# Two gated cross-attention blocks: the maxima's round trip through memory is issued by GpSimd between the two operations of the split

## The chip, the cores and the metric

The kernel runs on one core of a Trainium2 chip. The metric is the device time of one execution in microseconds. The engines are TensorE (PE), VectorE (DVE), ScalarE (ACT), GpSimd (POOL) and SyncE (SP), each with its own instruction stream; they meet at semaphores. SPq is SyncE's queue, in which transfers are issued.

## What is computed

Input x is 8 images of 128 x 256 and a context of the same shape. Four stages follow each other: a masked cross-attention over the 128 channels as 16 heads of 8, a quantised feed-forward part, a causal attention with 16 heads of 16, and a mixture of 8 experts. Only the first is touched:

```python
q = jnp.einsum('oc,bct->bot', Wq, target) + bq[None, :, None]
k = jnp.einsum('oc,bcs->bos', Wk, source) + bk[None, :, None]
v = jnp.einsum('oc,bcs->bos', Wv, source) + bv[None, :, None]
dot = jnp.einsum('bhdt,bhds->bhts', q, k) / math.sqrt(HEAD_DIM)
mask = target_mask[:, :, :, None] * source_mask[:, :, None, :]
dot = mask * dot - (1.0 - mask) * NEG
amap = jax.nn.softmax(dot, axis=-1) * mask
out = jnp.einsum('bhts,bhds->bhdt', amap, v)
```

with 256 positions on both sides, and x = x + tanh(g) * out.

## The kernel before

The first attention goes through the images in steps i = 0 to 11; a step has 8 places u, and several images are in flight in each step. For image b:

- In step b TensorE projects q and k (L1081, L1089), ScalarE copies them to nat (L526, L530) and takes the upper bf16 part (L535). GpSimd's split(b) takes the rest, rest = nat - upper (L404), ScalarE takes the middle part of it (L539), and GpSimd takes the lower part, parts = rest - middle (L406). The three parts stand in parts.
- SyncE stores them to memory (L310, qk_rows) and loads them back stacked, six rows for each channel of a head plus two free rows (L327, L328), to qst and kst. Five stacks are in rotation (NSTACK), so the stack of image b is read from step b + 2 on.
- In step b + 2 TensorE computes the scores for the maxima (L1121) and VectorE reduces each to the maxima of its rows (L761), 16 times a step. VectorE then splits the maxima in two bf16 parts (L768, L770).
- In step b + 3, at place 1, TensorE turns the maxima (L1138, turn_maxima), and ScalarE copies them to mrows (L555). They go to memory (L335, tensor maxima) and come back to the two free rows of qst for each half of the partitions (L343, two transfers). At place 6 of the same step TensorE begins the scores again, less the maxima (L1153), with one wait for both transfers (m_stacked). ScalarE takes the exponentials (L548), TensorE weighs v with them (L1182) from step b + 4 on.
- In step b + 3 GpSimd also adds the bias to v and spreads it (spread_v, L416, L425), and in step b + 5 it gates and scales the output and adds it to x (attn_out, L433 to L440), with VectorE's reciprocal of the sums (L777) of the swapped sums (L1199) in between. VectorE takes the statistics of that x in the third row maximum of the step after (L740).

The places are fixed by constants: FIRST = 3 * NP + 6 = 30 places after the start of step b for the scores less the maxima, MAXIMA_PLACE = 1 for the turning.

SyncE's stream issues in each step, in this order: store_maxima(i - 3), load_maxima(i - 3), store_masks(i), store_parts(i), load_stacks(i), and in some steps a load for later: the gate mask in step 3 (1 MB), w1f in step 4 (1 MB), w2f in step 5 (1 MB), the rest in step 6. Both transfers of the maxima stand behind waits, for mrows and for the store's landing, and everything behind waits with them. In steps 9 and 10 VectorE quantises the weights w1f and w2f (L796 to L800), and in steps 10 and 11 x (L817, L821).

GpSimd's stream issues in each step: split(i), the root of a variance (rstd_of, L395, L396), spread_v(i - 3), attn_out(i - 5). It issues no transfers.

Of the kernel before, what the change touches and what calls it, by code (L numbers as in the profile page):

```python
# [6 lines left out]
def gated_cross_attention_blocks(nc, x_in, ctx_in, mask_rows, mask_cols, g_xattn, g_ffn,  # L7
# [12 lines left out]
    NB, T, F = x_in.shape  # L20
# [58 lines left out]
    with stack:  # L79
# [185 lines left out]
        def _(sp):  # L265
# [63 lines left out]

            def store_maxima(b):  # L330

                sp.wait_ge(S["m_rows"], b + 1)
                if b:
                    sp.wait_ge(S["m_stacked"], 32 * b)
                sp.dma_start(maxima.rearrange("l e (a t) -> (l e a) t", a=NP), mrows[:, :, :].rearrange("k a t -> k (a t)"))\  # L335
                    .then_inc(S["m_stored"], 16)

            def load_maxima(b):

                sp.wait_ge(S["m_stored"], 16 * (b + 1))  # L340
                sp.wait_ge(S["s_ps"], 16 * (b + 1))
                for e in range(2):
                    sp.dma_start(qst[64 * e + NT:64 * e + SLOTS, b % NSTACK].rearrange("p a f -> p (a f)"), maxima[:, e, :])\  # L343
                        .then_inc(S["m_stacked"], 16)

            for i in range(NB + 3):
                if i >= 3:
                    store_maxima(i - 3)
                    load_maxima(i - 3)
                if i < NB:  # L350
# [32 lines left out]
        def _(pool):  # L383
# [14 lines left out]

            def split(b):

                pool.wait_ge(S["hi_ready"], b + 1)
                if b:
                    pool.wait_ge(S["split_ready"], b)
                pool.tensor_tensor(both(rest), both(nat), hi_parts[b % 2], ALU.subtract).then_inc(S["rest_ready"], 1)  # L404
                pool.wait_ge(S["mid_ready"], b + 1)
                pool.tensor_tensor(lo_parts[b % 2], both(rest), mid_parts[b % 2], ALU.subtract)\  # L406
                    .then_inc(S["split_ready"], 1)

            def spread_v(b):
# [39 lines left out]
            link(pool.memset(vaug[:, :, :, D1:D1 + 1], 1.0))  # L449

            for i in range(NB + 6):
                if EARLY <= i < NB:
                    split(i)
                if i >= 6:
                    rstd_of(1, i - 6, "mv1_ready", i - 5, "rstd1")
                if 3 <= i < NB + 3:
                    spread_v(i - 3)
                if 5 <= i < NB + 5:
                    attn_out(i - 5)
# [1018 lines left out]
```

## Time and profile before

| | |
|---|---|
| runs | 361.11 us median of 3 (358.82 to 361.33) |
| profiled execution | 358.89 us, of which span 357.1 us |
| granted TensorE clock | 0.972 of full speed |
| busy | PE 282.1 us (79%), DVE 290.3 (81%), ACT 189.2 (53%), POOL 120.6 (34%) |
| first attention | about 5 to 165 us of the span |
| maxima's store | 8 of 16 KB, from 36.5 to 140.2 us |
| maxima's loads | 16 of 8 KB |

Two engines are busy for four fifths of the span, so waits that both see decide as much as busy time does. All 26.75 MB of transfers of the program go through one queue, SyncE's.

### The profile page before, as it was taken

To read this page: it belongs to the slowest core of one execution; us is meant where nothing else is said; L and a number is where in the kernel's file an instruction comes from. 1 tells how busy PE (TensorE), PEld (TensorE's weight loads), DVE (VectorE), ACT (ScalarE), POOL (GpSimd) and SP (SyncE) were. 2 spreads that over 40 slices of the span, in tenths; PEclk is the share of its full clock that TensorE was granted. 3 is DMA by queue.
4 is the path that set the end of the run, shared out by engine and by line. 5 is a ranking of instruction groups with operands and counts; after the bars stand their busy time and mean duration, and the time that the engine had idled before them with its cause. 6 is when DMAs were issued, how large, how long until landed. Compare 5 with 4: busy or idle time off the path is not lost.

```text
span 357.1 us, 6095 instructions
## 1 busy us (share of the span) xinstructions
PE 282.1 (79%) x2072; PEld 140.4 (39%) x2082; DVE 290.3 (81%) x598; ACT 189.2 (53%) x331; POOL 120.6 (34%) x184
## 2 busy tenths in 40 slices
PE   2459687886787799884776678888898889999994
PEld 1212342333233333331455344455556534444441
DVE  2489778886879999998999597888886497888885
ACT  3401377866878769763454346667666153333332
POOL 2580413357273556655279631223211000000000
PEclk9999999899999999998899889999999999999998
DMA  5697683746755000700000300000000000000000
GB/s 151 192 311 228 171 261 100 237 140 196 235 169 141 5 4 6 237 0 0 3 0 3 117 1 0 2 3 0 2 0 2 2 1 1 15 15 25 22 15 29
DMA packets 34950, 27.14 MB, mean 76 GB/s; under 512 B 3000, under 2 KB 34248, under 8 KB 34664
## 3 DMA queue, kind: packets, MB, share of 16 engines
q1 hardware_dynamic: 34920, 26.75, 24.7%
q8 instruction: 17, 0.28, 0.3%
q14 instruction: 13, 0.11, 0.1%
HBM read 19.27 MB, written 8.20 MB: 77 GB/s over the span
## 4 chain that ended last, share of the span: by engine, by line
PE 36%; DVE 35%; issue 10%; DMA 7%; ACT 5%; SPq 4%; POOL 2%; ACTq 0%; DVEq 0%; POOLq 0%
PE PS L1386 13%; DVE m L761 6%; DMA maxima<-mrows 4%; DVE m L940 3%; PE PS L1121 3%; DVE qst L941 3%; PE PS L1153 3%; PE PS L1304 3%; DVE recip_z L777 2%; PE PS L1182 2%; PE PS L1333 2%; PE PS L1429 2%; DVE amax L898 2%; DVE wide L892 2%; SPq L268 2%
## 5 line engine op out<-in xcount | busy, mean ns | idle before, releaser
L761 DVE TENSOR_REDUCE m<-PS 128x2 f32<-128x512 f32 x128 | 79.9, 680 | 15.5 <-PE PS L1121 15.1
L548 ACT ACTIVATE wide<-PS 128x512 f32<-128x512 f32 x128 | 68.6, 594 | 27.4 <-PE PS L1153 27.1
L1121 PE MATMUL PS<-kst,qst 64*128 64x256 bf16 x256 | 48.8, 311 | 7.0 <-DMA kst<-qk_rows 4.8
L1153 PE MATMUL PS<-qst,kst 64*128 64x256 bf16 x256 | 41.6, 281 | 13.4 <-DVE m L761 6.5
L1182 PE MATMUL PS<-wide,vz 128*32 128x256 f32 x512 | 41.7, 398 | 1.9 <-ACT ozs L570 1.6
L713 ACT ACTIVATE hr<-hr 128x512 f32<-128x512 f32 x32 | 20.2, 630 | 40.1 <-DVE hr L1006 40.1
L1386 PE MATMUL PS<-w1f,xt 128*128 128x512 f32 x64 | 32.8, 594 | 0.0
L1386 PE MATMUL PS<-w2f,xt 128*128 128x512 f32 x64 | 32.7, 592 | 0.0
L1153 PEld LDWEIGHTS PS<-qst,kst 64*128 64x128 bf16 x256 | 16.4, 96 | 40.4 <-ACT wide L548 19.5
L1006 DVE TENSOR_TENSOR hr<-PS,wide 128x512 f32<-128x512 f32 x32 | 22.0, 689 | 9.2 <-PE PS L1386 8.3
L1050 DVE SCALAR_TENSOR_TENSOR acc<-hr,gates,acc 128x256 f32<-128x256 f32 x56 | 26.9, 481 | 1.2
L667 ACT ACTIVATE qst<-qst 128x1024 f32<-128x1024 f32 x16 | 16.9, 1054 | 18.8 <-DVE qst L941 18.8
L940 DVE TENSOR_REDUCE m<-PS 128x8 f32<-128x1024 f32 x16 | 19.5, 1220 | 6.6 <-PE PS L1304 6.6
L1121 PEld LDWEIGHTS PS<-kst,qst 64*128 64x128 bf16 x256 | 17.0, 100 | 18.0 <-DVE m L761 9.8
L395 POOL TENSOR_SCALAR var_eps<-mv 128x1 f32<-128x1 f32 x32 | 8.7, 271 | 44.0 <-DVE mv L741 43.6
L404 POOL TENSOR_TENSOR rest<-nat,parts 128x512 f32<-128x512 f32 x8 | 9.2, 1154 | 40.0 <-ACT parts L535 31.3
L1333 PE MATMUL PS<-ident,qst 128*128 128x128 f32 x128 | 17.8, 285 | 4.5 <-ACT wide L674 4.3
L396 POOL TENSOR_TENSOR rstd<-var_eps,power 128x1 f32<-128x1 f32 x32 | 20.0, 625 | 2.7
L740 DVE BATCH_NORM_STATS2 stats<-xs 128x6 f32<-128x256 f32 x32 | 13.3, 417 | 8.5 <-DMA xs<-in_x 8.1
L941 DVE TENSOR_TENSOR qst<-PS,m 128x1024 f32<-128x1024 f32 x16 | 19.6, 1224 | 0.5
L674 ACT ACTIVATE wide<-PS 128x1024 f32<-128x1024 f32 x16 | 16.4, 1026 | 5.9 <-PE PS L1333 5.9
L1304 PE MATMUL PS<-kst,nat 64*128 64x512 f32 x64 | 19.0, 672 | 0.0
(142 smaller groups left out, 524.1 us busy)
## 6 DMA issues: line engine op xcount, KB each, us to landing
qst<-qk_rows SPq DMA_DIRECT2D x7, 512.0 KB, 4.1
kst<-qk_rows SPq DMA_DIRECT2D x7, 512.0 KB, 5.5
qk_rows<-parts SPq DMA_DIRECT2D x8, 384.0 KB, 2.9
qk_rows<-parts SPq DMA_DIRECT2D x8, 256.0 KB, 3.1
qk_rows<-parts SPq DMA_DIRECT2D x8, 128.0 KB, 3.8
gate_mask<-in_mask_rows SPq DMA_DIRECT2D x1, 1024.0 KB, 7.2
w1f<-in_w_t SPq DMA_DIRECT2D x1, 1024.0 KB, 8.0
w2f<-in_w_t SPq DMA_DIRECT2D x1, 1024.0 KB, 8.5
```

Source lines behind the costliest of these rows:

```text
L548: act.activation(prob[:, u % 4, 2 * F * e:2 * F * (e + 1)], PS[:, RING + n % RING, :], ACT.Exp, scale=SCALE0).then_inc(S["prob_ready"], 1)
L761: dve.tensor_reduce(m32[:, :, e, pr], PS[:, n % RING, :].rearrange("p (w s) -> p w s", w=2), AX.X, ALU.max, negate=True).then_inc(S["s_max ...
L940: link(dve.tensor_reduce(m1[:, b % 2, hf, :], s, AX.X, ALU.max))
L941: dve.tensor_tensor(dif[:, b % 2, hf * NH2:(hf + 1) * NH2, :], s, m1[:, b % 2, hf, :].unsqueeze(2).broadcast_to([P, NH2, P]), ALU.subtract)\
L1006: dve.tensor_tensor(hb[:, n % 2, :], PS[:, n % 4, :], eb[:, 512 * c:512 * (c + 1)], ALU.add)\
L1050: dve.scalar_tensor_tensor(out=acc[:, b % 2, :], in0=h, scalar=g, in1=acc[:, b % 2, :], op0=ALU.mult, op1=ALU.add).then_inc(S["e_acc"], 1)
L1121: mm = pe.matmul(PS[:, n % RING, tt * F:(tt + 1) * F], qst[head, z, pr, tt * P:(tt + 1) * P], kst[head, z, pr, :], start=True, stop=True)
L1153: mm = pe.matmul(PS[:, RING + n % RING, st * F:(st + 1) * F], kst[head, z, pr, st * P:(st + 1) * P], qst[head, z, pr, :], start=True, stop ...
L1182: mm = pe.matmul(PS[32 * j:32 * j + 32, 6, what * F:(what + 1) * F], w[:, c0:c0 + 32], p, start=(g == 0), stop=(g == 7), skip_group_check= ...
L1304: mm = pe.matmul(PS[:, 2 * hf + q, :], qt[rows, b % 2, hf, :], kz[rows, b % 2, hf, :, :].rearrange("p v s -> p (v s)"), start=False, stop= ...
L1333: mm = pe.transpose(PS[:, 4 + h // 4, (h % 4) * P:(h % 4 + 1) * P], dif[:, b % 2, hf * NH2 + h, :], ident[:, :])
L1386: mm = pe.matmul(PS[:, q, :], xt[:, b, c, :], ew[c][:, 2 * q:2 * q + 2, :].rearrange("p e d -> p (e d)"), start=(c == 0), stop=(c == FC - 1))
```

## The change

The two functions that store and load the maxima move from SyncE's stream to GpSimd's, word for word but for the engine. Split is cut in its two operations, so that in each step GpSimd's stream is: rest, store of the maxima, lower part, loads of the maxima, and then as before. SyncE's stream is masks, parts, stacks and late loads only. The semaphores are the same.

```diff
-            def store_maxima(b):
-
-                sp.wait_ge(S["m_rows"], b + 1)
-                if b:
-                    sp.wait_ge(S["m_stacked"], 32 * b)
-                sp.dma_start(maxima.rearrange("l e (a t) -> (l e a) t", a=NP), mrows[:, :, :].rearrange("k a t -> k (a t)"))\
-                    .then_inc(S["m_stored"], 16)
-
-            def load_maxima(b):
-
-                sp.wait_ge(S["m_stored"], 16 * (b + 1))
-                sp.wait_ge(S["s_ps"], 16 * (b + 1))
-                for e in range(2):
-                    sp.dma_start(qst[64 * e + NT:64 * e + SLOTS, b % NSTACK].rearrange("p a f -> p (a f)"), maxima[:, e, :])\
-                        .then_inc(S["m_stacked"], 16)
-
             for i in range(NB + 3):
-                if i >= 3:
-                    store_maxima(i - 3)
-                    load_maxima(i - 3)
                 if i < NB:
                     store_masks(i)
                     store_parts(i)
...
-            def split(b):
+            def split_rest(b):
 
                 pool.wait_ge(S["hi_ready"], b + 1)
                 if b:
                     pool.wait_ge(S["split_ready"], b)
                 pool.tensor_tensor(both(rest), both(nat), hi_parts[b % 2], ALU.subtract).then_inc(S["rest_ready"], 1)
+
+            def split_low(b):
+
                 pool.wait_ge(S["mid_ready"], b + 1)
                 pool.tensor_tensor(lo_parts[b % 2], both(rest), mid_parts[b % 2], ALU.subtract)\
                     .then_inc(S["split_ready"], 1)
...
+            def store_maxima(b):
+
+                pool.wait_ge(S["m_rows"], b + 1)
+                if b:
+                    pool.wait_ge(S["m_stacked"], 32 * b)
+                pool.dma_start(maxima.rearrange("l e (a t) -> (l e a) t", a=NP), mrows[:, :, :].rearrange("k a t -> k (a t)"))\
+                    .then_inc(S["m_stored"], 16)
+
+            def load_maxima(b):
+
+                pool.wait_ge(S["m_stored"], 16 * (b + 1))
+                pool.wait_ge(S["s_ps"], 16 * (b + 1))
+                for e in range(2):
+                    pool.dma_start(qst[64 * e + NT:64 * e + SLOTS, b % NSTACK].rearrange("p a f -> p (a f)"), maxima[:, e, :])\
+                        .then_inc(S["m_stacked"], 16)
+
             for i in range(NB + 6):
                 if EARLY <= i < NB:
-                    split(i)
+                    split_rest(i)
+                if 3 <= i < NB + 3:
+                    store_maxima(i - 3)
+                if EARLY <= i < NB:
+                    split_low(i)
+                if 3 <= i < NB + 3:
+                    load_maxima(i - 3)
```

## Rows read from the trace of the kernel before

**Rows 1.** The page's part 4: the chain that ended last, by line.

```profile
PE PS L1386 13%; DVE m L761 6%; DMA maxima<-mrows 4%; DVE m L940 3%; PE PS L1121 3%; DVE qst L941 3%; PE PS L1153 3%; PE PS L1304 3%; DVE recip_z L777 2%; PE PS L1182 2%; PE PS L1333 2%; PE PS L1429 2%; DVE amax L898 2%; DVE wide L892 2%; SPq L268 2%
```

**Rows 2.** Waits: who waited for whom, us in total, times, longest us.

```profile
POOL attn L438 <- DVE recip_z L777: 7.9, 7, 2.0
...
SPq L343 <- DMA maxima<-mrows: 18.9, 8, 4.3
```

**Rows 3.** SyncE's issues in time: start us, us.

```profile
36.45 0.32 SPq L335 DMA_DIRECT2D maxima<-mrows  x1
...
52.35 0.33 SPq L335 DMA_DIRECT2D maxima<-mrows  x1
54.60 0.53 SPq L343 DMA_DIRECT2D qst<-maxima  x2
...
67.86 0.34 SPq L335 DMA_DIRECT2D maxima<-mrows  x1
...
78.49 1.16 SPq L268 DMA_DIRECT2D w2f<-in_w_t  x1
82.46 0.33 SPq L335 DMA_DIRECT2D maxima<-mrows  x1
87.21 0.54 SPq L343 DMA_DIRECT2D qst<-maxima  x2
...
99.97 0.33 SPq L335 DMA_DIRECT2D maxima<-mrows  x1
...
113.88 0.33 SPq L335 DMA_DIRECT2D maxima<-mrows  x1
...
127.24 0.31 SPq L335 DMA_DIRECT2D maxima<-mrows  x1
128.66 0.52 SPq L343 DMA_DIRECT2D qst<-maxima  x2
140.18 0.31 SPq L335 DMA_DIRECT2D maxima<-mrows  x1
```

**Rows 4.** TensorE in time at the wait for the maxima: [idle before <-releaser].

```profile
42.58 0.39 PE L1153 MATMUL PS<-qst,kst 64*128 64x256 bf16 x1 [1.86 <-DMA qst<-maxima]
...
56.47 0.28 PE L1153 MATMUL PS<-qst,kst 64*128 64x256 bf16 x1 [0.91 <-DMA qst<-maxima]
...
71.34 1.13 PE L1199 MATMUL PS<-ozs,swap_z 128*128 128x256 f32 x4
...
89.04 0.28 PE L1153 MATMUL PS<-qst,kst 64*128 64x256 bf16 x1 [2.17 <-DMA qst<-maxima]
...
104.89 0.28 PE L1153 MATMUL PS<-qst,kst 64*128 64x256 bf16 x1 [0.65 <-DMA qst<-maxima]
...
117.50 1.13 PE L1199 MATMUL PS<-ozs,swap_z 128*128 128x256 f32 x4
...
131.90 1.13 PE L1199 MATMUL PS<-ozs,swap_z 128*128 128x256 f32 x4
...
143.24 1.13 PE L1199 MATMUL PS<-ozs,swap_z 128*128 128x256 f32 x4
```

**Rows 5.** VectorE in time, behind the wait of image 3.

```profile
89.50 0.69 DVE L761 TENSOR_REDUCE m<-PS 128x2 f32<-128x512 f32 x1 [3.04 <-PE PS L1121]
```

**Rows 6.** GpSimd in time: the lower part of step 4, v's spreading in step 6.

```profile
53.88 1.16 POOL L406 TENSOR_TENSOR parts<-rest,parts 128x512 bf16<-128x512 f32 x1 [1.53 <-ACT parts L539]
...
86.79 1.20 POOL L425 TENSOR_SCALAR vz<-vsb,src_mask 128x128 f32<-128x128 f32 x2
```

**Rows 7.** GpSimd and VectorE in time, steps 9 and 10.

```profile
126.19 0.22 POOL L395 TENSOR_SCALAR var_eps<-mv 128x1 f32<-128x1 f32 x1 [3.14 <-DVE mv L741]
...
140.05 1.16 POOL L395 TENSOR_SCALAR var_eps<-mv 128x1 f32<-128x1 f32 x1 [1.50 <-DVE mv L741]
...
139.88 1.25 DVE L796 TENSOR_SCALAR w2f<-w2f,wscale 128x2048 f32<-128x2048 f32 x1
```

More of the change, by code:

```diff
@@ L407, in split @@
                     .then_inc(S["split_ready"], 1)
+            def split(b):
+                split_rest(b)
+                split_low(b)
             def spread_v(b):
```

## The prediction

> **What bounds the kernel now.** First the page's fourth part, the chain that ended last, by line. After the experts' matmuls (13%) and the row maxima (6%), the next longest line is no computation: the store of the maxima, 4% of the span [rows 1]. So this transfer is on the path, and it is the one that the change touches.
>
> Next the waits of SyncE's queue: SyncE stood 18.9 us in front of L343 until the store had landed [rows 2]. Everything behind L343 (the masks, the three stores of the split, the stacks, the big loads) waited with it. The question is whether anybody waits for those. The stacks of image b are stored in step b and first read in step b + 2, a whole step later, 13 to 17.5 us by the stores' starts [rows 3], so I cost SyncE's earlier issues at nothing. Their cover is that step; if it were gone, each would cost up to the hold-up, 2.4 us a step (18.9 / 8).
>
> Third the order in time, SyncE's and TensorE's. TensorE waits for the maxima at place 6 of a step, having turned them at place 1, so five places of its own work lie between. In each step I call S the time from the start of the store to the moment at which TensorE arrives at the wait (the end of the matmuls before it), and T the time from the start of the store to the first matmul behind the wait. TensorE idles T - S where that is positive. From [rows 3, 4]:
> image 0: S = 42.58 - 1.86 - 36.45 = 4.27, T = 6.13, wait 1.86;
> image 1: S = 3.21, T = 4.12, wait 0.91;
> image 2: S = 71.34 + 1.13 - 67.86 = 4.61, no wait;
> image 3: S = 4.41, T = 6.58, wait 2.17;
> image 4: S = 4.27, T = 4.92, wait 0.65;
> image 5: S = 4.75; image 6: S = 5.79; image 7: S = 4.19, no waits.
> The four waits are 5.59 us. That is all that a perfect transfer could give. VectorE has nothing queued then: behind image 3's wait it had idled 3.04 us, the wait and the swap of the sums before it [rows 4, 5]. So a wait at this place is lost in full.
>
> T has two halves. Without bulk traffic the store took 1.42 us from its start to the loads' start (image 6: 127.24 to 128.66), and the loads 1.87 and 1.83 us to the first matmul (54.60 to 56.47, 87.21 to 89.04) [rows 3, 4]. So T is 1.42 + 1.85 = 3.27 us undisturbed. With a 1 MB load issued 3.97 us ahead (78.49) the store of image 3 took 4.75 us [rows 3]. T beyond 3.27 is bulk: 2.86, 0.85, 3.31 and 1.65 us in images 0, 1, 3, 4.
>
> **The change part by part.** Removed: on SyncE, 8 stores, 16 loads and the waits ahead of them. Not on the path by themselves, cost nothing, gain nothing; the traffic of the split and of the stacks moves ahead by 1 to 4 us a step.
>
> Split_rest and split_low: the same two instructions, cost nothing. The store slips between them. In image 1 the store starts at 52.35, when the rest is just done (53.88 less the idle 1.53), and the lower part starts only at 53.88 because it waits for ScalarE [rows 3, 6]. So an issue of up to 1.5 us is hidden there, and GpSimd is free at the moment the rows are ready: the store starts no later than now. The loads come behind the lower part, which ends at 55.0 (53.88 plus its length of 1.16), 2.7 us after the store's start; a store that lands later than that is what ends last.
>
> Added on GpSimd: three issues a step. No row shows GpSimd issuing a transfer. From below an issue costs what it costs SyncE, 0.31 us for the store and 0.53 / 2 = 0.26 for a load [rows 3]; from above, what GpSimd's longest of these instructions costs, 1.16 us [rows 6]. I take 1.0 us, near the upper end, since it is work that GpSimd has to do by its own instructions, not a short command. Then T' = (1.42 - 0.31 + 1.0) + (1.85 - 0.53 + 2 x 1.0) = 2.11 + 3.32 = 5.43 us undisturbed. The two loads' issues follow each other, so three issues count.
> The Trainium skill (DMA: Bandwidth & Descriptors, "Specifications" and "Latency and other measured facts") has GpSimd's descriptors written in software, with about 1 us to the first byte against about 0.6 us from SyncE. By that alone T' would be some 0.4 us more for each of the two halves, about 4.1 us, and the change would be a gain, as in rival three.
>
> Bulk: in images 0 to 4 big transfers are still in flight. Today they add 2.2 us on average (8.67 / 4). From another engine the store need not stand behind them in the same queue, so the addition lies between 0 and 2.2; I take a third, 0.7 us, in images 0 to 4. T' there is 6.13.
>
> Contention with VectorE: image 6's store starts at 127.24, and image 7's at 140.18 inside a VectorE operation on the whole of w2f, 139.88 to 141.13 [rows 3, 7]. GpSimd's one-column operation, 0.22 us at 126.19, took 1.16 us inside the same operation [rows 7], so GpSimd is held. I add 1.2 us in image 6 (one such operation, on w1f), and 1.6 in image 7 (two in a row, of which half should hit); bounds 0 and 2.4 each.
> The Trainium skill (SBUF — State Buffer, the box on the "DVE blocks DMA" trap) says that such an operation keeps GpSimd from writing descriptors. The trace agrees for plain GpSimd work: 1.16 against 0.22 us.
>
> Sum of the new waits T' - S: 1.86, 2.92, 1.52, 1.72, 1.86 in images 0 to 4 = 9.88; image 5 5.43 - 4.75 = 0.68; image 6 6.63 - 5.79 = 0.84; image 7 7.03 - 4.19 = 2.84. Together 14.24 us, less today's 5.59: +8.65 us.
>
> What is behind the issues on GpSimd: rstd, the spreading of v and the gating of the output, 3 us later in a step plus the wait for the store, less what TensorE is later itself. The spreading now ends at 87.99 (86.79 + 1.20), before TensorE leaves the wait at 89.04 [rows 4, 6], and its result is needed only after the two places that follow, in the next step. The gating ends in a wait for the reciprocal, 7.9 us in 7 steps, 1.1 us a step [rows 2], and what follows is read by VectorE in the third maximum of the next step. So I cost it at nothing; without this cover it would be up to 3.0 - 1.1 - 1.2 = 0.7 us a step.
>
> The sum is made against the profiled execution: span 357.1 us, device time 358.89 us, 1.8 us around the span. It lies 2.2 us under the median of 361.11. 358.89 + 8.65 = 367.5, and 369.8 from the median. The runs shown lie on both sides, so I start from 360.0, halfway, here and for the rivals: 368.6, said as 368.5.
>
> **The rivals.**
> One, everything dearer: issues at 1.16 us each, and bulk that still costs its 2.2 us often, so T' = 7. Waits 7 - S: 2.73, 3.79, 2.39, 2.59, 2.73, 2.25, 1.21, 2.81 = 20.5, with VectorE's hold 23.3; +17.7, 378 us. For it: in three of eight steps the transfers of split and stacks now run beside the maxima. Against it: the queue is another.
> Two, it comes out even: an issue at about 0.6 us and no bulk: T' = 4.7, waits 0.43 + 1.49 + 0.09 + 0.29 + 0.43 + 0.51 = 3.2 and 2 of hold, against 5.6; 359.6 us. For it: GpSimd's one-column operations take 0.22 us, so it can be short. Against it: three issues in series.
> Three, on the other side, faster: the store and loads no longer queue behind bulk. With issues as on SyncE T' is 3.27 and only 0.06 us of wait is left in image 1; with issues of 0.5 us T' is 3.94 and it is 0.73. So 4.9 to 5.5 us saved, 355 us, if VectorE's hold costs nothing. It decides where T' is under 4.5 (waits then 0.23 + 1.29 + 0.09 + 0.23 + 0.31 = 2.2, a gain of 3.4 us, about 1%). For it: 4.75 against 1.42 us for the same store. The Trainium skill (DMA: Bandwidth & Descriptors, "Queues, rings and completion order") has each of the 16 engines take turns between the queues, by which a store on its own queue would not wait out a megabyte ahead of it.
> Four, GpSimd becomes the bound: v or the gated output comes late, in addition to the forecast, 0.7 to 1.5 us in some five steps: 374 us. Against it the slack above.
>
> **How the numbers follow.** Forecast 0.50 (363 to 373 by itself: issue of 0.8 to 1.1 us, hold 0 to 4.8), rival one 0.12, two 0.19, three 0.14, four 0.05. A measurement of this kernel can tell about 1% (3.6 us) from no change. Faster by more: rival three, less its weaker part, 0.13. Within 1%: rival two and a little of its neighbours, 0.21. Slower: 0.66. The range of 8 in 10 leaves out the better half of rival three and most of rival one: 357.5 to 375.
>
> **What would show it.** GpSimd's issues of maxima in the profile near 1.0 us each; the store's start to the loads' start 2.8 us or more in images 0 to 4 (the lower part's end), and loads' start to first matmul near 3.3 us (now 1.85); TensorE's wait for the maxima some 14 us in total instead of 5.6, in seven of eight steps; SyncE's split stores directly behind the split, with no wait for the maxima; image 7 the longest wait without bulk. Wrong if T' undisturbed is under 4.5, if the waits shrink in images 0 and 3 by more than they grow elsewhere, or if GpSimd's v or gating shows up as what TensorE or VectorE waits for.

## The result, and the profile after

The changed kernel is slower: 377.47 us median of 4 runs (374.31 to 378.21), against 360.37 us (358.82 to 361.33) for the kernel before, run beside it; ratio 1.0471 [1.0423, 1.0519], +17.1 us. The profiled execution after took 378.02 us, span 376.2 us. Medians and ranges, here and below, are of all executions; ratios and their 95% intervals are of the fast ones alone, within 1.5% of the fastest of their kernel.

Nearly all of the loss lies in the first attention. As its end I take the start of VectorE's first operation on the hidden values of the feed-forward part that follows: 166.0 us in the trace before and 183.4 us after, +17.4 us. What follows takes 191.1 us before and 192.8 after. The line for the kernel before, by groups of instructions on VectorE (line, operation, output and inputs, count, shortest, median and longest ns, first start to last start), and the same line after:

```profile
L892 DVE SCALAR_TENSOR_TENSOR wide<-PS,inv,b x8: 1178/1284/1285, 166.0 to 189.9; 128x1024 f32<-128x1024 f32 x8
```
```profile
L902 DVE SCALAR_TENSOR_TENSOR wide<-PS,inv,b x8: 1179/1283/1284, 183.4 to 207.3; 128x1024 f32<-128x1024 f32 x8
```

The chain that ended last (the page's part 4) now holds two lines of transfers where [rows 1] had the store alone at 4%: the loads lead the store.

```profile
PE 42%; DVE 22%; issue 10%; DMA 9%; POOL 8%; ACT 4%; SPq 3%; ACTq 0%; POOLq 0%; DVEq 0%
PE PS L1396 16%; DMA qst<-maxima 5%; PE PS L1192 4%; PE PS L1163 3%; PE PS L1131 3%; DMA maxima<-mrows 3%; DVE m L950 3%; DVE qst L951 3%; PE PS L1314 2%; PE PS L1343 2%; PE PS L1439 2%; DVE amax L908 2%; DVE wide L902 2%; SPq L268 2%; POOL qst L452 2%
```

The waits (who waited for whom: us in total, times, longest us). TensorE's wait for the maxima has gone from 5.59 us in four steps to 16.3 in seven. GpSimd's gating, which [rows 2] show waiting 7.9 us in 7 steps, now waits less. VectorE, at its row maxima, waits for TensorE 27.1 us instead of 15.1, so it loses the time too (the first line is of the kernel before):

```profile
DVE m L761 <- PE PS L1121: 15.1, 19, 3.0
```
```profile
POOL attn L426 <- DVE recip_z L787: 4.5, 4, 2.0
DVE m L771 <- PE PS L1131: 27.1, 20, 3.2
PE PS L1163 <- DMA qst<-maxima: 16.3, 7, 3.3
```

Step 4 in time (start us, us, engine, line; in brackets what the engine idled before and for what), image 1's round trip. [Rows 3, 4, 6] have the same step before:

```profile
54.01 0.58 POOL L444 DMA_DIRECT2D maxima<-mrows  x1 [0.27 <-ACT mrows L565]
55.28 1.15 POOL L390 TENSOR_TENSOR parts<-rest,parts 128x512 bf16<-128x512 f32 x1 [0.69 <-PE PS L1131]
56.38 1.03 POOL L452 DMA_DIRECT2D qst<-maxima  x2
56.45 1.52 SPq L310 DMA_DIRECT2D qk_rows<-parts  x3
60.07 0.39 PE L1163 MATMUL PS<-qst,kst 64*128 64x256 bf16 x1 [3.12 <-DMA qst<-maxima]
61.03 1.08 PE L1192 MATMUL PS<-wide,vz 128*32 128x256 f32 x8
```

Three things are to be seen. An issue on GpSimd is short: 0.58 us the store, 1.03 us both loads. The loads start 2.37 us behind the store, at the end of the split's lower part, and SyncE issues its three split stores 0.07 us later, beside them; the loads then take 3.69 us to the first matmul. And this matmul takes 0.39 us, the group that weighs the values behind it 1.08 us; the same group took 0.64 us in the kernel before:

```profile
57.01 0.64 PE L1182 MATMUL PS<-wide,vz 128*32 128x256 f32 x8
```

The last point is a second loss, and the forecast has no term for it. Each attention step can be cut into T', store start to first matmul behind the wait, and the rest R, from there to the next store. Where TensorE does not wait (before: images 2, 5, 6 and 7; after: image 5), T is the time from the store's start to TensorE's arrival. Per image, us:

| image | T before | T' forecast | T' after | wait forecast | wait after | R before | R after | clock in R, before / after |
|---|---|---|---|---|---|---|---|---|
| 0 | 6.13 | 6.13 | 7.29 | 1.86 | 3.31 | 9.77 | 10.04 | |
| 1 | 4.12 | 6.13 | 6.06 | 2.92 | 3.12 | 11.39 | 12.07 | 0.85 / 0.77 |
| 2 | 4.61 | 6.13 | 6.20 | 1.52 | 2.21 | 10.03 | 11.07 | 1.00 / 0.85 |
| 3 | 6.58 | 6.13 | 6.32 | 1.72 | 2.18 | 10.93 | 12.86 | 1.00 / 0.73 |
| 4 | 4.92 | 6.13 | 6.17 | 1.86 | 2.01 | 8.99 | 10.95 | 1.00 / 0.75 |
| 5 | 4.75 | 5.43 | 5.30 | 0.68 | 0 | | | |
| 6 | 5.79 | 6.63 | 5.97 | 0.84 | 0.44 | | | |
| 7 | 4.19 | 7.03 | 6.92 | 2.84 | 3.00 | | | |

T sums to 41.1 before, 50.2 after: +9.1 us. R over all eight steps is +8.0 us, of which 5.9 in images 0 to 4. With 0.2 us of later start this is the +17.4, but for rounding. The stretches of R for images 3 and 4, and the attention from the first wait to its end, in windows (window; its length; busy us and count of PE, PEld, DVE, ACT, POOL; granted clock, share of full speed; DMA share; GB/s), before and then after:

```profile
34.34:166.00 131.66, 104.95 (x1099) 44.28 (x1098) 113.59 (x215) 91.49 (x181) 63.85 (x86) 0.99 0.43 131
89.04:99.97 10.93, 8.33 (x102) 3.42 (x102) 9.09 (x16) 9.20 (x18) 3.65 (x5) 1.00 0.82 247
104.89:113.88 8.99, 6.92 (x92) 2.98 (x92) 8.32 (x15) 8.03 (x16) 4.96 (x9) 1.00 0.72 209
```
```profile
34.34:183.40 149.06, 115.10 (x1099) 47.51 (x1098) 114.08 (x214) 92.07 (x181) 75.86 (x110) 0.89 0.38 115
95.73:108.59 12.86, 10.94 (x102) 4.38 (x102) 9.22 (x16) 9.58 (x18) 4.71 (x7) 0.73 0.58 167
114.76:125.71 10.95, 8.99 (x92) 3.69 (x92) 8.83 (x16) 8.31 (x16) 4.04 (x7) 0.75 0.36 97
```

The same 1099 matmuls take 115.10 us instead of 104.95, and the granted clock over the attention is 0.89 instead of 0.99; in the two short stretches it is 0.73 and 0.75 instead of full speed. VectorE and ScalarE have the same work and the same time.

The clock falls in stretches, and not each time right behind the maxima's wait. In the changed kernel it stood at its lower level, half speed (1.2 of 2.4 GHz), at 58.9 to 65.7, 79.4 to 82.8, 96.4 to 99.9, 103.3 to 106.7, 120.3 to 127.2 161.3 to 168.1 and from 181.8 us on; in the kernel before at 63.7 to 67.1 alone. Windows of images 3 and 4 after, in the same columns, and the instruction ahead of the second fall:

```profile
96.44:99.85 3.41, 3.41 (x26) 1.14 (x18) 3.41 (x5) 2.51 (x6) 2.49 (x4) 0.50 0.57 163
103.20 1.14 PE L1099 MATMUL PS<-cs,wk 128*128 128x256 f32 x2 [1.92 <-issue]
103.27:106.68 3.41, 3.41 (x24) 1.31 (x26) 1.70 (x4) 1.67 (x4) 0.00 (x0) 0.50 0.46 134
114.76:120.33 5.57, 3.97 (x52) 1.46 (x52) 4.94 (x8) 5.06 (x9) 4.04 (x6) 1.00 0.69 187
120.33:125.71 5.38, 5.01 (x40) 2.23 (x40) 3.89 (x9) 3.25 (x8) 0.00 (x1) 0.50 0.02 4
```

In image 3 the first fall comes 0.7 us behind the wait's end, the second behind another idle of 1.92 us, at the keys' projection (1.43 us in the kernel before). In image 4 it comes 5.6 us behind the wait's end, behind two idles of 1.22 and 0.55 us that the kernel before has too, at full clock. And the length of one wait doesn't decide: image 3 waited 2.17 us before and 2.18 us after, and R ran at 1.00 before and at 0.73 after. What decides is open. For image 0 the table has no clock: the traces record no clock before 46.7 us (before) and 48.7 us (after), and until then a matmul of the scores takes 0.39 us instead of 0.28, in both kernels, as at half speed.

The two last images, in time. VectorE works on whole weights there:

```profile
140.14 1.06 POOL L444 DMA_DIRECT2D maxima<-mrows  x1 [4.21 <-PE PS L1131]
142.64 2.08 POOL L452 DMA_DIRECT2D qst<-maxima  x2 [1.45 <-DMA maxima<-mrows]
155.87 1.55 POOL L452 DMA_DIRECT2D qst<-maxima  x2 [1.45 <-DMA maxima<-mrows]
156.91 0.38 SPq L353 DMA_DIRECT2D w1f<-in_expert_w  x1
157.33 0.58 SPq L353 DMA_DIRECT2D w2f<-in_expert_w  x1
160.55 0.40 PE L1163 MATMUL PS<-qst,kst 64*128 64x256 bf16 x4 [3.00 <-DMA qst<-maxima]
```

The issues are held (1.06 and 2.08 us against 0.58 and 1.03). In image 7 the first expert weights, 2 MB, are issued 1.0 us behind the loads and share the DMA engines with them: 4.68 us from the loads' start to the matmul. In the kernel before SyncE issued these weights 2.1 us behind the loads (143.73 after 141.59).

### The profile page after: what moved, and what is told of

Same layout as the page of the kernel before. It is cut to its first block, busy times and chain, and to the rows that moved or that the text cites. A ratio compares the mean times of both kernels' runs of the same rounds, so it can differ in the third digit from the quotient of the medians.

```text
span 376.2 us, 6095 instructions
## 1 busy us (share of the span) xinstructions
PE 297.6 (79%) x2072; PEld 146.8 (39%) x2082; DVE 291.7 (78%) x598; ACT 189.8 (50%) x331; POOL 132.7 (35%) x208
## 4 chain that ended last, share of the span: by engine, by line
PE 42%; DVE 22%; issue 10%; DMA 9%; POOL 8%; ACT 4%; SPq 3%; ACTq 0%; POOLq 0%; DVEq 0%
PE PS L1396 16%; DMA qst<-maxima 5%; PE PS L1192 4%; PE PS L1163 3%; PE PS L1131 3%; DMA maxima<-mrows 3%; DVE m L950 3%; DVE qst L951 3%; PE PS L1314 2%; PE PS L1343 2%; PE PS L1439 2%; DVE amax L908 2%; DVE wide L902 2%; SPq L268 2%; POOL qst L452 2%
## 5 line engine op out<-in xcount | busy, mean ns | idle before, releaser
L771 DVE TENSOR_REDUCE m<-PS 128x2 f32<-128x512 f32 x128 | 80.4, 682 | 27.9 <-PE PS L1131 27.1
L1163 PE MATMUL PS<-qst,kst 64*128 64x256 bf16 x256 | 44.3, 303 | 22.3 <-DMA qst<-maxima 16.3
L1131 PE MATMUL PS<-kst,qst 64*128 64x256 bf16 x256 | 51.1, 327 | 6.9 <-DMA kst<-qk_rows 4.7
L1192 PE MATMUL PS<-wide,vz 128*32 128x256 f32 x512 | 46.2, 436 | 1.7 <-ACT ozs L580 1.4
L1163 PEld LDWEIGHTS PS<-qst,kst 64*128 64x128 bf16 x256 | 17.6, 100 | 51.1 <-DMA qst<-maxima 19.6
L1396 PE MATMUL PS<-w1f,xt 128*128 128x512 f32 x64 | 35.5, 639 | 0.0
L1396 PE MATMUL PS<-w2f,xt 128*128 128x512 f32 x64 | 34.6, 624 | 0.0
L1131 PEld LDWEIGHTS PS<-kst,qst 64*128 64x128 bf16 x256 | 18.4, 104 | 18.9 <-DVE m L771 9.7
L376 POOL TENSOR_SCALAR var_eps<-mv 128x1 f32<-128x1 f32 x32 | 7.9, 248 | 37.9 <-DVE mv L751 37.4
L1396 PEld LDWEIGHTS PS<-w2f,xt 128*128 128x128 f32 x64 | 13.0, 204 | 17.0 <-issue 17.0
L377 POOL TENSOR_TENSOR rstd<-var_eps,power 128x1 f32<-128x1 f32 x32 | 18.2, 568 | 2.7
```

The source lines that it names most:

```text
L771: dve.tensor_reduce(m32[:, :, e, pr], PS[:, n % RING, :].rearrange("p (w s) -> p w s", w=2), AX.X, ALU.max, negate=True).then_inc(S["s_max ...
L1131: mm = pe.matmul(PS[:, n % RING, tt * F:(tt + 1) * F], qst[head, z, pr, tt * P:(tt + 1) * P], kst[head, z, pr, :], start=True, stop=True)
L1163: mm = pe.matmul(PS[:, RING + n % RING, st * F:(st + 1) * F], kst[head, z, pr, st * P:(st + 1) * P], qst[head, z, pr, :], start=True, stop ...
L1192: mm = pe.matmul(PS[32 * j:32 * j + 32, 6, what * F:(what + 1) * F], w[:, c0:c0 + 32], p, start=(g == 0), stop=(g == 7), skip_group_check= ...
L1396: mm = pe.matmul(PS[:, q, :], xt[:, b, c, :], ew[c][:, 2 * q:2 * q + 2, :].rearrange("p e d -> p (e d)"), start=(c == 0), stop=(c == FC - 1))
```

## The experiments

Two questions. Which part of the edit lengthens the round trip: the store or the loads, the issue or what travels beside it? And is the second half, the slower step behind the wait, the clock's answer to the longer wait, or something the edit does by itself?

### Which part lengthens the round trip

**SyncE's old order kept.** The changed kernel, but SyncE waits at the head of each step until the loads have landed, as it did before:

```diff
             for i in range(NB + 3):
+                if i >= 3:
+                    sp.wait_ge(S["m_stacked"], 32 * (i - 2))
                 if i < NB:
                     store_masks(i)
```

> The changed kernel, with SyncE waiting in each step until the maxima are back before it stores the masks and the split, as its order was before. Theory collision: the maxima's loads are late because SyncE's stores of the split (768 KB) start in the same microsecond (loads to first matmul 3.5 to 3.95 us in images 1 to 4, against 1.85 before). Then they fall to about 2.7 us here, TensorE's waits in images 1 to 4 and 7 fall by about 1.2 us each, and the time is 6 us or more under the changed kernel's 377.5: about 370. Theory GpSimd's own path: the landing itself is slower from GpSimd, so nothing changes much: 376 to 379, loads to first matmul still 3.5 us.

Measured: 373.32 us (368.82 to 376.57), ratio 1.0311 [1.0206, 1.0416]. In images 0 to 4 the loads take 2.56, 2.41, 2.76, 2.48 and 2.54 us to the first matmul, in images 1 to 4 instead of 3.5 to 3.95: the collision with the split's stores is real. But the big loads come later too, and now meet the store. Image 1:

```profile
49.32 1.26 SPq L268 DMA_DIRECT2D gate_mask<-in_mask_rows  x1
53.66 0.58 POOL L446 DMA_DIRECT2D maxima<-mrows  x1 [0.27 <-ACT mrows L567]
58.21 1.03 POOL L454 DMA_DIRECT2D qst<-maxima  x2 [2.13 <-DMA maxima<-mrows]
60.62 0.39 PE L1165 MATMUL PS<-qst,kst 64*128 64x256 bf16 x1 [4.02 <-DMA qst<-maxima]
```

The megabyte of gate_mask was issued 4.3 us ahead of the store on SyncE's queue; the store, on GpSimd's own, still took 4.55 us until the loads could start. So a queue of its own doesn't carry the store past bulk. By the Trainium skill (DMA: Bandwidth & Descriptors, "Queues, rings and completion order") the engines take turns between queues, and by that a store of 16 KB alone on its queue would be served soon. The measured 4.55 us, about the 4.75 of [rows 3] on the shared queue, decides against that here.

**Only the store on GpSimd.** SyncE issues the loads at the head of its step, as before (the first lines are SyncE's loop, the last GpSimd's):

```diff
             for i in range(NB + 3):
+                if i >= 3:
+                    load_maxima(i - 3)
                 if i < NB:
                     store_masks(i)
...
-                if 3 <= i < NB + 3:
-                    load_maxima(i - 3)
```

> The changed kernel with only the store left on GpSimd; SyncE issues the two loads ahead of the masks, as before. Theory GpSimd's own path: half of the loss sits in the loads (3.5 us against 1.85 to the first matmul) and in their place behind the lower part; both go, waits fall from 16.3 to about 7 us, time about 363 to 366. Theory collision: the loads now also stand ahead of the split's stores, so the same time is expected; e1 tells the two apart. If the store from GpSimd is what costs (landing over 3 us), the time stays above 368.

Measured: 362.19 us (358.14 to 364.7), ratio 1.0028 [0.9973, 1.0082]: no difference from the kernel before that these runs can tell. TensorE waits 5.4 us in all, the attention ends at 166.5. The store from GpSimd in images 1 and 2:

```profile
52.85 0.56 POOL L454 DMA_DIRECT2D maxima<-mrows  x1 [0.29 <-ACT mrows L573]
56.22 0.55 SPq L335 DMA_DIRECT2D qst<-maxima  x2
69.93 0.55 POOL L454 DMA_DIRECT2D maxima<-mrows  x1 [0.27 <-ACT mrows L573]
71.66 0.56 SPq L335 DMA_DIRECT2D qst<-maxima  x2
```

Undisturbed it takes 1.73 us to the loads' start, 0.3 more than SyncE's 1.42; behind bulk 3.37. So the store's move by itself costs 0.8% at most, and the loss needs the loads' move.

**Only the loads on GpSimd**, the store back on SyncE (again first SyncE's loop, then GpSimd's):

```diff
             for i in range(NB + 3):
+                if i >= 3:
+                    store_maxima(i - 3)
                 if i < NB:
...
-                if 3 <= i < NB + 3:
-                    store_maxima(i - 3)
```

> The counterpart of e2: the changed kernel with the store back on SyncE (ahead of the masks) and only the loads on GpSimd, behind the lower part. Theory collision and place: the loads are again issued at the lower part's end and beside SyncE's stores of the split, so most of the loss is here: loads to first matmul 3.5 us or more in images 1 to 4, time 372 to 376. Theory that the store carries half of the loss: 366 to 369.

Measured: 370.44 us (369.73 to 371.26), ratio 1.0308 [1.0255, 1.036]; TensorE's waits are 3.83, 3.14, 2.94, 1.90 and 1.98 us in images 0 to 4 and 0.78 in image 7, the attention's end 179.1. The loads start 2.62 to 2.63 us behind the store in images 1 to 4 (behind the lower part's end), although an undisturbed store has landed after 1.42. Two thirds of the loss come with the loads alone, less than was expected (372 to 376). The two halves, 0.3 and 3.1%, don't add up to the 4.7% of both together; why is open.

**The loads ahead of the lower part** of the split on GpSimd:

```diff
-                if EARLY <= i < NB:
-                    split_low(i)
                 if 3 <= i < NB + 3:
                     load_maxima(i - 3)
+                if EARLY <= i < NB:
+                    split_low(i)
```

> The changed kernel with the maxima's loads ahead of the split's lower part on GpSimd. The loads are then issued when the store has landed and not when the lower part is done, and they are ahead of SyncE's stores of the split. Theory collision and place: loads to first matmul fall from 3.5 to 3.95 us to about 2.6 in images 1 to 4, store to loads stays between 2 and 2.7; TensorE's waits fall by 5 us or more to about 11, the time to 368 to 371. Theory GpSimd's own path: the time falls by under 2 us.

Measured: 375.98 us (371.8 to 378.44), ratio 1.0436 [1.0365, 1.0507]; the expected gain didn't come. The loads take 2.45, 2.54, 3.59, 2.41 and 2.48 us (in four of them no split stores travel beside them now; in image 2 these start 1.4 us before the loads have landed), but store to loads is 4.65, 3.67, 2.27, 3.87 and 2.08 us, where it was 4.86 in image 0 and 2.36 to 2.68 in the next four. The lower part now waits for the store's landing, and with it SyncE's queue moves back, and the big loads come nearer to the store again, as in the first experiment (gate_mask is issued 5.3 us ahead of image 1's store, 10.2 in the changed kernel; w2f 7.0 us ahead of image 3's, 9.3 in the changed one). The same kernel, one more execution, for its trace:

> The kernel of e7 once more for its trace only: GpSimd issues the loads ahead of the lower part, SyncE's big loads last in the step. As e7: store to loads 3.5 to 4.7 us in the three images whose step before ends in a load of 1 MB (images 0, 1 and 3), about 2.2 in the others, loads to first matmul 2.5.

Measured: 376.79 us, store to loads of 4.78, 2.69, 3.36, 4.07 and 2.08. Images 0, 3 and 4 repeat; image 1 is under the 3.5 expected and image 2 over the 2.2, so the nearness of a big load doesn't explain every image.

### The second half: what a longer wait draws behind it

**The wait alone.** The kernel before, with no transfer on GpSimd; SyncE stores the maxima a second time and waits for that too, which makes T longer. Nothing else moves, but that ScalarE too waits for the second store before it writes mrows again (not shown):

```diff
...
                 sp.wait_ge(S["m_stored"], 16 * (b + 1))
+                sp.dma_start(maxima.rearrange("l e (a t) -> (l e a) t", a=NP), mrows[:, :, :].rearrange("k a t -> k (a t)"))\
+                    .then_inc(S["m_again"], 16)
+                sp.wait_ge(S["m_again"], 16 * (b + 1))
                 sp.wait_ge(S["s_ps"], 16 * (b + 1))
```

> The kernel before, where SyncE stores the maxima a second time behind the first and waits for it before it loads: a round trip 1.4 us or more longer with GpSimd out of it. Theory waits and clock: waits rise from 5.6 to about 14 us, the granted clock falls behind each wait of over 2 us as in the changed kernel, and the time rises by more than the waits alone, +11 to +13 us: 371 to 373. Theory waits alone: +8, 368 to 369. Theory that GpSimd's lateness or its share of the work is what costs: under +4.

Measured: 368.6 us (366.34 to 370.04), ratio 1.0254 [1.0166, 1.0343], +8.8 against the 359.84 beside it. TensorE's waits are 12.2 us, +6.6, and the attention ends 11.1 us later. R of images 3 and 4 is 12.45 and 10.53 us at clocks of 0.75 and 0.79, where the kernel before has 10.93 and 8.99 at full clock. So the second loss comes without GpSimd, and without another order: longer round trips are enough for it. It isn't tied to the wait just ahead, though: image 4 waited 0.45 us, less than the 0.65 of the kernel before, and its R ran at 0.79, with the fall 6.1 us behind the wait.

**Filling the wait.** If idleness costs the clock, matmuls that nobody needs, put just ahead of the waits, should give it back. In the changed kernel, with results that are not used. The first place is ahead of the waits of images 0 and 1, the second is in the swap of the sums, ahead of those of images 2, 3, 4 and 7:

```diff
+                    if b < 2:
+                        pe.wait_ge(S["v_evac"], b + 1)
+                        for _ in range(3):
+                            pe.matmul(PS[:, 7, F:2 * F], wk[:, :], cs[:, b, :], start=True, stop=True)
                     pe.wait_ge(S["m_stacked"], 32 * (b + 1))
...
+                if b in (0, 1, 2, 5):
+                    for _ in range(3):
+                        pe.matmul(PS[:, 7, F:2 * F], wk[:, :], cs[:, b, :], start=True, stop=True)
```

> The changed kernel with three more matmuls (wk by the context, to a free half of bank 7, results not used) ahead of TensorE's wait in images 0 to 4 and 7, some 2 us of work in place of idle time. Theory clock: TensorE no longer idles 2 to 3 us, the granted clock does not fall behind these waits (steps at 0.87 to 0.89 now), and the time falls by 3 to 5 us to 373 to 374 although work is added. Theory waits alone: the clock does not matter, the time stays at 377 or rises by up to 1 us.

Measured: 373.04 us (370.33 to 380.91), ratio 1.0369 [1.0263, 1.0475]. The direction is the expected one, the interval wide. So the changed kernel and the filled one were run once more, side by side:

> The changed kernel again, unaltered, on the same chip and in the same rounds as e6 and e7. 376 to 378.

> The kernel of e4 again, beside the changed kernel. Theory clock: 3 to 5 us faster than e5 although it has 18 matmuls more. Theory waits alone: as e5 or up to 1 us slower.

Measured: changed 376.59 us (373.42 to 377.52), ratio 1.0455 [1.0399, 1.0511]; filled 374.08 (372.39 to 378.34), ratio 1.0392 [1.0335, 1.0449]. The medians differ by 2.5 us, the intervals overlap. The traces are clearer than the times. R of images 3 and 4 in the filled kernel, in the same columns as the windows above:

```profile
96.86:108.06 11.20, 8.60 (x103) 3.50 (x103) 9.37 (x17) 9.47 (x18) 5.30 (x8) 1.00 0.65 192
114.12:123.38 9.26, 7.18 (x96) 3.06 (x100) 8.59 (x16) 8.29 (x16) 3.83 (x6) 1.00 0.43 115
```

Full clock, 11.20 and 9.26 us, where the changed kernel has 12.93 and 10.94 in the run beside it. R of images 1 to 4 sums to 41.9 us against 47.1 there and 41.3 in the kernel before. So the clock explains nearly all of these 5.8 us. Half of the gain is lost again in T': 34.3 us in images 0 to 4, against 31.8. That isn't the fillers' own time, as TensorE still waited for the maxima behind them, 1.28, 2.08, 1.49, 1.61 and 0.77 us: the transfers landed later. Why is open.

**The same fillers in the kernel before**, two matmuls at each of the same six places, as a control:

```diff
+                        for _ in range(2):
+                            pe.matmul(PS[:, 7, F:2 * F], wk[:, :], cs[:, b, :], start=True, stop=True)
```

> Control: the kernel before with two more matmuls ahead of the wait in images 0 to 4 and 7. Its clock stays up behind the waits anyway (1.00 in images 0, 2, 3 and 4), so the matmuls give nothing back and cost what they exceed the waits by, 0.4 in image 1, 1.3 in 2, 0.6 in 4 and 1.3 less the slack in 7: 361 to 364, at any rate not under 360. If fillers speed up any kernel, for whatever reason, it falls under 359.

Measured: 360.99 us (357.67 to 366.24), ratio 1.0079 [1.0023, 1.0135]. The medians differ by 0.8 us (360.16 beside it), and the profiled execution's attention ends at 165.4 us, no later than the 166.0 of the kernel before. Where the waits are short the fillers speed up nothing, and cost at most a little over 1%.

**Fillers in the kernel that stores twice**, three at each of the six places:

```diff
+                        for _ in range(3):
+                            pe.matmul(PS[:, 7, F:2 * F], wk[:, :], cs[:, b, :], start=True, stop=True)
```

> The kernel of e3 (the kernel before with the store made twice, 368.6 us, no GpSimd in it) with three more matmuls ahead of the wait in images 0 to 4 and 7. Theory clock: the stretches behind the waits of images 3 and 4 (12.45 and 10.53 us at 0.75 and 0.79) fall to 11.2 and 9.3, the time to 365 to 367. Otherwise 369 or more, since work was added.

Measured: 368.95 us (362.91 to 371.33), ratio 1.0241 [0.9993, 1.049]. The times are inconclusive: the median is that of the kernel without them. The trace is not. From 44.8 us on, where the trace's record of it begins, the clock is at full speed to the attention's end, which is at 171.2 us instead of 177.1, and R of images 3 and 4 is 10.95 and 8.99 us instead of 12.45 and 10.53, the length that it has in the kernel before:

```profile
91.36:102.31 10.95, 8.34 (x102) 3.43 (x102) 9.11 (x16) 9.21 (x18) 4.46 (x6) 1.00 0.81 243
108.50:117.49 8.99, 6.92 (x92) 2.98 (x92) 8.32 (x15) 8.03 (x16) 3.70 (x7) 1.00 0.72 209
```

What follows the attention took 3.4 us longer in this execution (194.5 against 191.1 us), which hides part of it in the total.

### A short round trip, and still slow

**Loads ahead, and the big loads moved.** In the kernel with the loads ahead of the lower part, SyncE issues the big loads of steps 3 to 6 between the split's stores and the stacks, so that they don't meet the store:

```diff
                 if i < NB:
                     store_parts(i)
+                if i == 3:
+                    load("ld_gate", (gate_mask[:, :, :], bcast(mask_rows, P)))
...
                 if i < NB:
                     load_stacks(i)
-                if i == 3:
-                    load("ld_gate", (gate_mask[:, :, :], bcast(mask_rows, P)))
...
```

> The kernel of e7 (loads ahead of the lower part) with the big loads in the gap, as in e8. Theory bulk: what e7 kept on losing is the store behind big loads; without it the store lands in about 1.9 us and the whole round trip from GpSimd is 4.4 us, its waits some 5 us in total, the clock stays up, and the time falls by 10 us or more from 376 to 362 to 366. If GpSimd's own path is what costs, it stays above 370.

Measured: 374.08 us (371.71 to 374.71), ratio 1.0407 [1.0365, 1.0448]: a miss of 8 us at least. T' of the first five images is 6.39, 4.60, 6.10, 6.21 and 4.47, sum 27.8, near the 26.4 of the kernel before. Image 4's round trip shows what GpSimd costs with nothing in the way, 1.45 us of landing behind an issue of 0.63, then 2.39 us for the loads:

```profile
105.98 0.63 POOL L443 DMA_DIRECT2D maxima<-mrows  x1 [0.27 <-ACT mrows L564]
108.06 1.01 POOL L451 DMA_DIRECT2D qst<-maxima  x2 [1.45 <-DMA maxima<-mrows]
110.45 0.28 PE L1162 MATMUL PS<-qst,kst 64*128 64x256 bf16 x1 [0.45 <-DMA qst<-maxima]
```

Yet R of these images is 57.5 us, as in the changed kernel, with clocks of 0.75 and 0.79 in images 3 and 4. The waits are 11.7 us in seven images.

**Two fillers at each of the six places in that kernel:**

```diff
+                        for _ in range(2):
+                            pe.matmul(PS[:, 7, F:2 * F], wk[:, :], cs[:, b, :], start=True, stop=True)
```

> The kernel of e11 (loads ahead of the lower part, big loads in the gap; round trips as short as before in images 1 and 4) with two more matmuls ahead of the wait in images 0 to 4 and 7, some 1.3 us, results not used. Theory clock: e11's 374 is not its waits, which are 6 us over those of before, but the stretches behind them at 0.75 to 0.85 of the clock (12.2 to 13.5 us from the first matmul to the next store in images 3 and 4, 9.0 to 10.9 before). With TensorE busy these go to 9.3 and 11.2 us as in e6, and the time falls by 4 us or more to 370 or less. Theory that something else lengthens these stretches: 374 or more.

Measured: 372.86 us (370.11 to 376.67), ratio 1.0428 [1.0313, 1.0543], another miss. In image 3 the filler did its part: the clock is 1.00 right behind the wait. Then TensorE idled again, 2.55 us, at the projection of the keys, which waits until ScalarE has copied the queries, and the clock fell there. ScalarE was late because its copy of the output (ozs) waited 1.25 us for GpSimd's gating of the image before, and GpSimd does this gating behind the maxima's issues and the lower part. Windows, and the instructions of it:

```profile
94.34:98.00 3.66, 2.99 (x36) 1.30 (x38) 3.20 (x4) 2.17 (x4) 3.56 (x6) 1.00 0.90 276
102.00:105.00 3.00, 2.80 (x18) 1.14 (x18) 1.00 (x2) 1.07 (x4) 0.00 (x0) 0.50 1.08 299
...
97.47 0.72 POOL L421 TENSOR_TENSOR attn<-ozs,gate_odd 128x256 f32<-128x256 f32 x1
98.27 0.60 ACT L579 ACTIVATE ozs<-PS 128x512 f32<-128x512 f32 x1 [1.25 <-issue]
102.20 1.19 PE L1098 MATMUL PS<-cs,wk 128*128 128x256 f32 x2 [2.55 <-issue]
```

0.50 is the lower of the clock's two levels, 1.2 GHz of 2.4. The moved big loads don't open this gap: with them in the same place but SyncE issuing the maxima (next section) TensorE idles 1.51 us there, and 1.43 in the kernel before; with the loads ahead of the lower part and the big loads unmoved it idles 2.46. It comes with GpSimd's lateness. The copy of ozs waited 1.24 and 1.45 us for the gating in images 2 and 3 of the kernel without fillers too. What of the 57.5 us each gap causes is open.

### The big loads moved, with SyncE issuing the maxima

**The kernel before, with the big loads in the same gap** (the diff above, on the kernel before, SyncE issuing the maxima):

```diff
                     store_parts(i)
+                if i == 3:
+                    load("ld_gate", (gate_mask[:, :, :], bcast(mask_rows, P)))
...
                 if i < NB:
                     load_stacks(i)
```

> The kernel before, with the loads of the gate mask, w1f, w2f and the rest issued behind the stores of the split and ahead of the stacks, in the gap in which SyncE waits for those stores to land, instead of last in the step. Theory bulk: the traffic of a step ends some 3 us earlier, the maxima's store lands in 1.5 to 2.5 us instead of 2.2 to 4.75 in images 1 to 4, the waits fall from 5.6 to about 3 us and the time by 2 to 3 us to 357. If the store's lateness comes from something else, no change.

Measured: 358.68 us (355.84 to 359.96) against 360.58 beside it, ratio 0.9967 [0.9936, 0.9998]: a gain of a third of a per cent, if it is one, as the interval all but reaches 1. Store to loads is 4.41, 1.46, 1.45, 1.45 and 1.44 us in images 0 to 4, where [rows 3] show up to 4.75; image 3, whose store took the 4.75:

```profile
80.97 0.33 SPq L335 DMA_DIRECT2D maxima<-mrows  x1
82.42 0.54 SPq L343 DMA_DIRECT2D qst<-maxima  x2
```

TensorE's waits shrink from 5.59 us to 2.80 in image 0 and 0.17 elsewhere, and the attention ends at 162.6 instead of 166.0.

**Step 2's small constants moved too**, to step 3, to shorten image 0's store:

```diff
-                if i == 2:
+                if i == 3:
                     load("ld_late", (causal[:, :], c_causal), (head_of[:, :], c_head), (iota_e[:, :], c_iota))
```

> The kernel of e8 with the three small late loads (causal, head_of, iota) moved from the end of step 2 to the gap of step 3 as well. Theory bulk: the store of image 0 then has only the stacks ahead of it, its 4.4 us fall to 3 or less and its wait from 2.8 to about 1.5; 1 us under e8, 357.5. If the stacks alone hold it, as e8.

Measured: 359.03 us (356.59 to 361.62), ratio 0.9981 [0.9944, 1.0019]. Image 0's store still takes 4.08 us, so the small constants aren't what holds it. No gain over the one above, and this interval, of nearly the same kernel, holds 1.

## Why the prediction was wrong, point by point

- **The size.** Forecast 368.5 us, +8.65 from 360.0, range 357.5 to 375; measured 377.47. The sign was right, and slower had 0.66. Rival one's 378 is near the time, but not by its mechanism: it has T' = 7 and waits of 23.3 us, and the waits are 16.3.

- **The step that failed: "So a wait at this place is lost in full."** It is lost in full and more follows. The row behind it (VectorE idle too) excludes a gain, not a further loss, and the sum counted microseconds of waiting one for one. Measured: the forecast part, T', grew by 9.1 us, against +8.65; the part behind it, R, by 8.0, and has no term. Its cause in images 1 to 4 is TensorE's clock in R: shown by the doubled store (no GpSimd, R longer by 1.5 us in each of images 3 and 4 at 0.75 and 0.79), by the fillers in that kernel (R of both back to the length before, at full clock) and by those in the changed kernel (R of images 1 to 4 back from 47.1 to 41.9 us, three of the four at full clock). The kernel before had a warning: the clock stood at half speed for 3.4 us of image 1's R. By the Trainium skill (TensorE: Matmul & The Clock Gate, "HAM oscillation — how this bites in real kernels"), a wait for transfers between groups of matmuls lets the clock fall, so that the next group starts at the lower level. The trace agrees in image 1, where the clock fell during the wait and the group behind it took 1.08 instead of 0.64 us. It doesn't in image 4, where the fall came 5.6 us behind the wait.

- **"I take 1.0 us, near the upper end": too dear.** Measured 0.58 us for the store and 1.03 / 2 = 0.52 for a load. The near row was the lower bound, 0.31 and 0.26, not the 1.16 us of a whole tile's arithmetic; the argument "it is work that GpSimd has to do by its own instructions" was none. Undisturbed T' is 4.47 and 4.60 us instead of 5.43 (images 4 and 1 of the kernel with the loads ahead and the big loads moved); the prediction's own sign of being wrong was "T' undisturbed is under 4.5".

- **"Bulk ... I take a third, 0.7 us": too cheap.** In images 1 to 4 T' is 6.06 to 6.32, so 1.5 to 1.9 us above undisturbed. The forecast of 6.13 a step, 24.5 in these four, met the 24.75 measured by luck: this error and the one before cancel. The additions are two: the loads stand behind the lower part (store to loads 2.36 to 2.68 us, against 2.08 where only the landing holds them), and the split's stores travel beside them (3.5 to 3.95 us to the first matmul, against 2.4 to 2.8 with SyncE's order kept).

- **"I cost SyncE's earlier issues at nothing": wrong.** The cover named was the time until the stacks are read. What they cost is what they collide with: with SyncE's order kept the loads fall from 3.5 to 3.95 us to 2.4 to 2.8. That "three of eight steps" run beside the maxima stood in rival one, and belonged in the forecast, for images 1 to 4.

- **"The store starts no later than now": right** relative to the row maxima. The store waits for ScalarE 0.27 us and slips between the two operations, as in image 1; moved alone, it costs nothing that shows (ratio 1.0028).

- **VectorE's hold, 1.2 and 1.6 us: right in kind.** In image 6 the issues take 1.06 and 2.08 us instead of 0.58 and 1.03, 1.5 us more. Image 7's T' is 6.92 against a forecast of 7.03, but of another make: the held issues are 0.7 us of it (0.78 and 1.55 us), and the larger part is the 2 MB of expert weights, now issued right behind the loads. Loads to matmul took 4.68 us; with SyncE's order kept it was 3.00. By the Trainium skill (SBUF — State Buffer, the "DVE blocks DMA" trap) a VectorE operation in a two-port mode keeps GpSimd from writing descriptors. The trace agrees: the store's issue inside the operation on the whole of w1f (139.82 to 141.10 us) took 1.06 against 0.58 us.

- **GpSimd's later work at nothing: nearly right here, wrong for the variants.** Its gating waits for the reciprocal 4.5 us where it waited 7.9, so the slack took most of the delay up. But the prediction looked only at the gating's end. ScalarE's next copy of the output waits for its first half: 0.31 us in image 5 of the changed kernel, and 1.24 and 1.45 us in images 2 and 3 of the kernel with the loads ahead and the big loads moved. There rival four's mechanism occurs.

- **Rival three (own queue, faster): refuted** by 3.37 and 4.55 us for a store from GpSimd behind bulk. **Rival two** has the issue near its true price (0.6 us), but its "no bulk" fails.

- **Open.** What makes the clock fall in one stretch and not in another. Of R's growth in images 5 to 7 (2.1 us), the 0.9 in images 5 and 6 is not the clock, which was at 1.00; in image 7 (1.2 us) it was at half speed for 6.8 us, and no run tests it there. How the 374 us of the kernel with a short round trip divide between ScalarE's waits for GpSimd and the clock. And how much of the time fillers can give back, with medians 2.5 us apart and intervals that overlap.

## What to carry to other kernels

Price a new wait on TensorE by two terms: the wait, and what the clock does in the work that follows. Here 9.1 us of longer round trips came with 8.0 us of slower steps behind them. Read the second term from the granted clock stretch by stretch, since the length of a single wait doesn't tell it. Small urgent transfers get no way past megabytes by an engine of their own; when the bulk is issued matters. And an engine that takes over transfers brings its own stream behind their waits: with the big loads moved in both, the kernel takes 358.68 us with SyncE issuing the maxima and 374.08 with GpSimd.

## What the runs showed of the hardware that was not expected

- TensorE idles of about 2 us a step can cost the clock: with waits of 2.18 and 2.01 us (images 3 and 4) the stretches behind ran at 0.73 and 0.75, and right behind an idle of 2.55 us the clock was 0.50. With matmuls in the wait the same stretches ran at 1.00. But they need not: behind 2.17 us (kernel before, image 3) it stayed at 1.00.
- A queue of its own gives a small store no way past bulk: 4.55 us behind 1 MB issued 4.3 us earlier on SyncE, 3.37 us in another run, against 1.73 without bulk.
- An issue on GpSimd takes 0.55 to 0.63 us for the store (0.77 in image 0) and about 0.52 a load, twice SyncE's 0.31 and 0.26; under a VectorE operation on a whole weight the store's takes 1.06, and one of the two loads' 1.55.
